# Attention scores of a vision transformer: two heads at a time on two row halves of TensorE

**Profile.** The page is one execution under the profiler, slowest core; times in us unless marked ns, Lnnn a source line. Parts: engine busy times, 40 slices in busy tenths (PEclk is TensorE's granted clock), DMA queues, the critical chain, the costliest instruction groups (busy, mean ns, idle before and its releaser), DMA issues.

```text
span 915.9 us, 20023 instructions
## 1 busy us (share of the span) xinstructions
PE 685.3 (75%) x6566; PEld 574.9 (63%) x6567; DVE 598.3 (65%) x1537; ACT 379.6 (41%) x1276; POOL 358.5 (39%) x514
## 2 busy tenths in 40 slices
PE   2358989899898989989898999999523888880000
PEld 1347778788787878878877888887422666660000
DVE  2666578777687786768778776856896555561222
ACT  1334537365473645637364564646001444340000
POOL 0112235253432634354263432312103655527885
PEclk9778899999999999999999999999755898895555
DMA  6220010111101011100111100000021443432333
GB/s 178 92 87 30 28 38 12 34 39 34 39 0 58 16 34 39 34 33 6 34 39 34 39 1 12 1 12 2 10 93 37 118 127 108 117 98 73 95 93 83
DMA packets 41520, 47.09 MB, mean 51 GB/s; under 512 B 9798, under 2 KB 35429, under 8 KB 41361
## 3 DMA queue, kind: packets, MB, share of 16 engines
q1 hardware_dynamic: 9494, 17.85, 6.1%
q0 software_dynamic: 10336, 12.17, 5.9%
q10 hardware_dynamic: 21659, 16.66, 5.8%
HBM read 34.58 MB, written 12.00 MB: 51 GB/s over the span
## 4 chain that ended last, share of the span: by engine, by line
PE 31%; issue 28%; POOL 19%; DVE 15%; DMA 3%; ACT 2%; POOLq 1%; SPq 1%; DVEq 0%; ACTq 0%
POOL qk L1698 5%; POOL arena L1557 5%; PE proj L448 5%; DVE xin L1060 4%; PE proj L450 4%; PE proj L449 4%; PE back L448 2%; PE back L449 2%; PE back L450 2%; PE front L531 2%; PE score L724 2%; PE front L448 1%; PE ptps L506 1%; DMA bs2row<-in_L_ffn_bs_dram 1%; PE front L449 1%
## 5 line engine op out<-in xcount | busy, mean ns | idle before, releaser
L821 ACT ACTIVATE arena<-score,negmax 111x111 f32<-111x111 f32 x352 | 119.6, 359 | 48.5 <-DVE negmax L1031 47.7
L1557 POOL TENSOR_TENSOR arena<-arena,rinv 111x444 f32<-111x444 f32 x88 | 81.6, 927 | 147.4 <-DVE rinv L1036 147.3
L448 PE MATMUL proj<-xnt,wqkv 128*128 128x222 f16 x352 | 96.1, 273 | 2.5 <-DVE xnt L1111 1.4
L450 PE MATMUL proj<-xnt,wqkv 128*128 128x222 f16 x352 | 95.7, 272 | 0.0
L449 PE MATMUL proj<-xnt,wqkv 128*128 128x222 f16 x352 | 95.5, 271 | 0.0
L810 ACT ACTIVATE qk<-proj 128x444 f16<-128x444 f32 x88 | 47.6, 541 | 81.5 <-PE proj L450 81.5
L821 ACT ACTIVATION_READ_ACCUMULATOR arena<-score,negmax 111x1 f32 x352 | 74.3, 211 | 0.0
L1021 DVE SCALAR_TENSOR_TENSOR qk<-proj,qk 128x444 f16<-128x444 f32 x88 | 53.9, 613 | 31.2 <-ACT qk L810 30.7
L828 ACT ACTIVATE arena<-ptps 111x444 f16<-111x444 f32 x88 | 48.2, 548 | 49.7 <-PE ptps L506 49.7
L1040 DVE SCALAR_TENSOR_TENSOR arena<-ptps,arena 111x444 f16<-111x444 f32 x88 | 54.4, 618 | 21.5 <-ACT arena L828 21.1
L1031 DVE TENSOR_REDUCE negmax<-score 111x4 f32<-111x444 f32 x88 | 53.3, 606 | 21.9 <-PE score L450 21.8
(11 more groups left out here) (257 smaller groups left out, 2430.7 us busy)
## 6 DMA issues: line engine op xcount, KB each, us to landing
xin<-in_x_dram SPq DMA_DIRECT2D x22, 324.0 KB
y_rows<-qk ACTq DMA_DIRECT2D x54, 128.0 KB, 2.5
pair<-in_L_ffn_We_dram ACTq DMA_DIRECT2D x24, 256.0 KB, 3.2
hrows<-in_L_attn_w_qkv_dram SPq DMA_DIRECT2D x4, 768.0 KB, 7.3
xf_rows<-xf ACTq DMA_DIRECT2D x11, 222.0 KB
out_dram<-hrows SPq DMA_DIRECT2D x30, 72.0 KB
wqkv<-in_L_ffn_be_dram SPq DMA_DIRECT2D x1, 2048.0 KB, 7.1
hrows<-in_L_attn_w_out_dram SPq DMA_DIRECT2D x2, 512.0 KB, 3.5
```

The lines of the kernel that those rows point to most:

```text
L448: pe.matmul(dst, lh[0], rh[0], start=first, stop=False, **kw)
L450: return pe.matmul(dst, lh[1], rh[0], start=False, stop=last, **kw)
L821: ins = nc.scalar.activation(probs[0:R, u % 3, j, :], score_ps[u % 2][0:R, j * R:(j + 1) * R], ACT.Exp, bias=negmax[0:R, u, j:j + 1], accu ...
L1557: Q.tensor_tensor(probs[0:R, u % 3], probs[0:R, u % 3], rinv[0:R, u, :].unsqueeze(2).to_broadcast([R, HU, R]), ALU.mult).then_inc(probs_re ...
```

**Starting point.**

| | us |
|---|---|
| median of 3 runs | 920.59 (916.66 to 924.15) |
| span of the profiled execution | 915.9 |
| TensorE matmuls busy | 685.3 (75%) |
| TensorE weight loads busy | 574.9 (63%) |
| VectorE busy | 598.3 (65%) |
| ScalarE busy | 379.6 (41%) |
| GpSimd busy | 358.5 (39%) |
| score products, three groups of 352 | 60.4, 60.3, 60.2 |
| exponentials (352) | 119.6 |

**Computes.**

```python
q, k, v = (qkv[0], qkv[1], qkv[2])
q = q * scale
sim = jnp.einsum('bhid,bhjd->bhij', q, k)
attn = jax.nn.softmax(sim, axis=-1)
out = jnp.einsum('bhij,bhjd->bhid', attn, v)
out = jnp.transpose(out, (0, 2, 1, 3)).reshape(b, n, DIM_INNER)
return out @ w_out
```

**Change tried.** TensorE no longer computes one unit after the other. It takes the units in pairs (even and odd heads of the same four chunks) and alternates between them with each product: one goes to rows 0 to 63 and the first bank, the next to rows 64 to 127 and the second bank. A pair waits for the exponentials of both units of the pair before. The number of products is the same. The second half of the loop body is written out in a new order on TensorE, ScalarE and VectorE; GpSimd is unchanged.

```diff
-            def scores(g, u):
-                t, half, par = u // 4, u // 2 % 2, u % 2
-                if u == 0:
+            def score_pair(g, w):
+
+                t, half = w // 2, w % 2
+                if w == 0:
                     pe.wait_ge(proj_lo, done(12, g, 7))
-                if not (isinstance(g, int) and g == 0 and u < 2):
-                    pe.wait_ge(exp_done, done(8, g, u - 2))
-                bk = score_ps[u % 2]
-                rows = slice(64 * par, 64 * par + 64)
-                pe.matmul(bk[0:R, 0:HU * R], maskl[rows, :], maskr[rows, :], start=True, stop=False)
+                if not (isinstance(g, int) and g == 0 and w == 0):
+                    pe.wait_ge(exp_done, done(8, g, 2 * w - 1))
+                ts = slice(t * R, (t + 1) * R)
+                rows = [slice(64 * par, 64 * par + 64) for par in range(2)]
+                for par in range(2):
+                    pe.matmul(score_ps[par][0:R, 0:HU * R], maskl[rows[par], :], maskr[rows[par], :], start=True, stop=False)
                 for j in range(HU):
                     ch = 4 * half + j
-                    ts = slice(t * R, (t + 1) * R)
-                    ins = mm3(bk[0:R, j * R:(j + 1) * R],
-                              (qk[rows, 0, ch, ts], qk[rows, 1, ch, ts]),
-                              (qk[rows, 0, KI + ch, ts], qk[rows, 1, KI + ch, ts]), False, j == HU - 1)
-                ins.then_inc(scores_ready, 1)
+                    for n, (l, r) in enumerate(((0, 0), (0, 1), (1, 0))):
+                        for par in range(2):
+                            ins = pe.matmul(score_ps[par][0:R, j * R:(j + 1) * R], qk[rows[par], l, ch, ts],
+                                            qk[rows[par], r, KI + ch, ts], start=False, stop=j == HU - 1 and n == 2)
+                            if j == HU - 1 and n == 2:
+                                ins.then_inc(scores_ready, 1)
...
+                score_pair(g, 1)
+                turn_probs(g, 0)
+                if not first:
+                    gate(g - 1)
+                    pe.wait_ge(proj_lo, done(12, g, 8))
+                    shared_hidden(g - 1, 0)
+                turn_probs(g, 1)
+                attend(g, 0)
+                if not first:
+                    pe.wait_ge(proj_lo, done(12, g, 9))
+                    shared_hidden(g - 1, 1)
+
+                score_pair(g, 2)
+                turn_probs(g, 2)
+                attend(g, 1)
+                project(g, 10)
+                turn_probs(g, 3)
+                attend(g, 2)
+                project(g, 11)
+
+                score_pair(g, 3)
+                turn_probs(g, 4)
+                attend(g, 3)
...
+                probs_hi(g, 2)
+                exps(g, 4)
+                attend_hi(g, 0)
+                if not first:
+                    shared_hi(g - 1, 0)
+                project_hi(g, 10)
+                probs_hi(g, 3)
+                exps(g, 5)
...
+                row_max(g, 2)
+                row_max(g, 3)
+                probs_lo(g, 0)
+                if not first:
+                    gate_out(g - 1)
+                row_inv(g, 2)
+                if not last:
+                    token_rows(g + 1)
+                if not first:
+                    shared_gate(g - 1, 0)
+                probs_lo(g, 1)
+                row_inv(g, 3)
+                if not last:
+                    token_moments(g + 1)
+                if not first:
+                    shared_gate(g - 1, 1)
+
+                row_max(g, 4)
+                row_max(g, 5)
+                probs_lo(g, 2)
+                attend_lo(g, 0)
+                row_inv(g, 4)
+                project_lo(g, 10)
+                probs_lo(g, 3)
...
```

More of the change, by code:

```diff
@@ L629, in body @@
                     embed(g + 1, 0)
-                scores(g, 0)
+                score_pair(g, 0)
                 project(g, 9)
@@ L633, in body @@
                     turn_xf(g - 1)
-                scores(g, 1)
                 if not last:
                     embed(g + 1, 1)
[L637 to L652, removed]
+                score_pair(g, 1)
[20 more added lines that the diff above has]
+                if not last:
+                    turn_rows(g + 1)
+                turn_probs(g, 5)
+                attend(g, 4)
+                if not first:
+                    shared_down(g - 1)
             pe.wait_ge(prep, PREP - 1)
@@ L904, in body @@
                 project_hi(g, 9)
+                exps(g, 1)
                 if not first:
                     xf_hi(g - 1)
[L907 to L920, removed]
+                probs_hi(g, 0)
+                exps(g, 2)
+                if not first:
+                    shared_tanh(g - 1, 0)
+                probs_hi(g, 1)
+                exps(g, 3)
+                if not first:
+                    shared_tanh(g - 1, 1)
+                probs_hi(g, 2)
[6 more added lines that the diff above has]
+                exps(g, 5)
+                if not first:
+                    shared_hi(g - 1, 1)
+                project_hi(g, 11)
+                probs_hi(g, 4)
+                exps(g, 6)
+                attend_hi(g, 1)
+                if not last:
+                    rows_hi(g + 1)
+                probs_hi(g, 5)
+                exps(g, 7)
             pixels_hi(0, 0, 0)
@@ L1296, in body @@
                 project_lo(g, 8)
-                row_max(g, 0)
                 if not last:
                     embed_out(g + 1, 0)
+                row_max(g, 0)
+                row_max(g, 1)
+                project_lo(g, 9)
+                if not last:
                     embed_moments(g + 1, 0)
                 row_inv(g, 0)
-                project_lo(g, 9)
                 if not first:
                     xf_lo(g - 1)
-                row_max(g, 1)
+                row_inv(g, 1)
                 if not last:
@@ L1308, in body @@
                     embed_moments(g + 1, 1)
[L1309 to L1336, removed]
@@ new lines, in body @@
+                row_max(g, 4)
[5 more added lines that the diff above has]
+                probs_lo(g, 3)
+                row_inv(g, 5)
+                if not last:
+                    for t in range(2):
+                        norm_rows(g + 1, t)
+                project_lo(g, 11)
+                if not first:
+                    for j in range(2):
+                        shared_lo(g - 1, j)
@@ L1338, in _ @@
+                row_max(g, 6)
+                row_max(g, 7)
+                probs_lo(g, 4)
+                attend_lo(g, 1)
+                row_inv(g, 6)
+                if not last:
+                    rows_lo(g + 1)
+                probs_lo(g, 5)
+                if not first:
+                    shared_add(g - 1)
             for t in range(2):
```

**Outcome.** New time over old: 1.0214, so slower.

The changed kernel takes 940.17 us (median of 4 runs, 936.1 to 940.76) against 920.0 us: ratio 1.0214, 95% interval 1.0178 to 1.0251. It is slower by about 20 us, or 2%. The prediction was 932 us, within 902 to 956.

What follows compares the result with a forecast made beforehand. TensorE was taken as the bound: full overlap saves about 40 us, waits cost 45 us, near 925 us; without overlap near 955 us. With partial overlap likeliest it predicted 932 us, 8 times in 10 between 902 and 956 us.

Steps and rivals of the forecast that it cites:

- The strongest rival: Score pairs on TensorE: each needs both banks free, so reordering ScalarE and VectorE only moves waits; 930 to 960 us.
- a partial overlap is likeliest: Score products on TensorE: the two row halves overlap partly; full overlap would save about 40 us over 11 passes.
- waits of about 4 us per pass, 45 us in all: TensorE waits from lost double buffering: about 2.7 us before the fourth pair and 1.5 us after it.
- The way to the other side: Halves overlap fully, a third of the waits is left: 40 us saved for 15, 896 us; faster by over 1%: 0.25.

**Why the prediction was right, and which terms were mis-sized.**

**The main cause.** TensorE did get its gain, and lost more than that to waits on the other engines; its lower clock came on top. Alternating between the two row halves cut a pair of score units from 1.9 to 0.95 us, 42 us over 44 pairs. But now eight heads come at once, both score banks have to be emptied before the next pair, and maxima, exponentials, normalisation and copies for a pair stand in the queues of VectorE, ScalarE and GpSimd behind other work. TensorE's waits for them rose from 1.6 to 44.7 us between 100 and 600 us; for all 11 passes that is some 53 us, an estimate (a pass takes about 56 us, so 9 of them lie in this stretch). The ten passes from the first to the last are 21.9 us longer in the profiled executions, nearly the whole difference of their spans (22.7 us). TensorE is idle there for 47.5 us more, against 38 us saved by 40 pairs: 9.5 us of the difference. The other 12 us or so go mostly to the clock, an estimate: its mean fell from 0.97 to 0.94, and a pass of the changed kernel at 0.94 takes 1.2 us more than one at 0.97.

**That it is the queues was shown by moving work in them.** TensorE's program was left as changed in these. With the second shared gate and the late low parts behind the row maxima on VectorE, the kernel took 920.64 us instead of 940.17; with the attention's copies ahead of the exponentials as well, 914.22 us; with GpSimd normalising before its side work, 908.59 us, 1.2% faster than the kernel before. Each step took away the wait that it was aimed at, but parts of it came back elsewhere: TensorE's new waits between 100 and 600 us were 44.7, 38.0, 27.7 and 30.4 us. At a granted clock of 0.97 a pass took 56.15 us in the changed kernel, 54.51, 53.26 and 53.62 us after one, two and three of these moves, and 54.39 us before the change. So the first two moves shorten a pass by themselves. The third does not: its gain is that more passes ran at a higher clock. What decides how often the clock falls in one order or another stays open.

**The strongest rival: a pair needs both banks free, and no order hides that.** It is half right. Pairing without alternating, in the old order of the other engines, costs 47 us (964.83 against 917.91 us), and with alternating the old order still takes 936.47 us, there with 29.5 us of direct waits of the scores for the exponentials. Both numbers hold a part of the clock: at 0.97 a pass takes 56.03 and 54.88 us in these two, against 54.39 us before. The rival is wrong in that the cost is not fixed: in the new order that direct wait is 2.1 us, and the three moves of work brought back 32 us, a part of them by the clock.

**Step "a partial overlap is likeliest": wrong.** From the pace of about 52 ns, which products with 16 moving columns nearly shared, it was left open whether the halves can share it. The 24 products of a pair take the time of twelve: each half keeps its pace, one product about every 52 ns, and two products, one in each half, start about 3 ns apart. The overlap is full, since the halves need not share the pace at all. The Trainium skill, in "TensorE: Matmul & The Clock Gate", section "Part 3: Packing small matmuls", says that matmuls in different row groups run at the same time; the trace agrees, with 0.95 us for a pair instead of 1.9. The Trainium skill gives in the same page, "TensorE: Matmul & The Clock Gate", section "Wait — 56ns, not 53.3ns?", about 25 ns as the shortest distance of two matmul starts; the trace does not agree, since the two products of a pair start about 3 ns apart, and 25 ns is only their average.

**Step "waits of about 4 us per pass, 45 us in all": the right mechanism, somewhat too small.** With full overlap the sum gave 925 us, and the kernel took 940 us. Of these 15 us the waits are about 8 (some 53 us by the estimate above instead of 45). The order of events was as foreseen: the maxima of the third pair start at 434.22 us, 2.4 us after its scores are issued, since gates and token moments are served first. The sum had waits before and after the fourth pair only. It left out that the second unit's transpose waits for GpSimd (1.03 us per pass), whose order wasn't changed: a bias row and the token scale stand in front. The rest is for the most part a term that the prediction put at nothing, the clock: behind waits of 1.01 and 0.83 us the products of the last projection went from 0.22 to 0.43 us apart, from the level of 2.4 GHz to that of 1.2 GHz. Two passes of the changed kernel (length, busy times, clock), and one of the kernel before:

```profile
134.88:191.03 56.15, 47.28 (x505) 40.43 (x505) 41.88 (x102) 28.83 (x100) 22.53 (x31) 0.97 0.10 31
191.03:248.36 57.33, 48.75 (x505) 41.04 (x505) 42.05 (x102) 28.93 (x100) 22.53 (x31) 0.94 0.09 30
```

```profile
406.38:460.77 54.39, 50.89 (x506) 43.75 (x505) 41.58 (x102) 28.82 (x100) 22.20 (x31) 0.97 0.10 31
```

At the same clock a pass is 1.8 us longer than before: TensorE is idle for 8.9 us of it instead of 3.5, and four pairs save 3.8 us. With the clock at 0.94 it is 2.9 us longer, so the clock takes 1.2 us of such a pass. Four of the ten passes are such ones, and in the last three the kernel before ran at the full clock (1.00) and the changed one did not. Over all passes the clock's part is by these estimates about as large as that of the waits beyond the gain.

**The way to the other side** (a full overlap with only a third of the waits, 896 us) did not happen in the changed kernel, but the three moves went that way and reached 908.59 us.

**That 932 us came near 940 us was partly luck.** An overlap that was taken too small made the forecast too slow; waits that were a little too small and a clock that was left out made it too fast. The direction rested on waits that take back the gain, and that was right: they took all of it and about 10 us more. The other half of the slowdown, the clock's, was not foreseen.

**What to carry to other kernels.**

Where an engine that is nearly always busy is made faster, count what it hands over at once and what it needs back before it can go on; the gain is real only if the engines behind it serve the hand-over first. After such a change, read the waits of the relieved engine by what released them, go to that engine's timeline, and look at what stood in front in its queue: here, work that wasn't urgent could be moved behind. Then compare passes at the same granted clock, since a clock that falls more or less often can hide or feign what a move has brought. The Trainium skill says in "TensorEngine Tiling (Array Packing)", section "PSUM Bottleneck", that packing speeds up TensorE and not the emptying of PSUM; the trace agrees: reading the maxima of a unit out of its bank takes VectorE 0.61 us before and after, while TensorE's part of a pair fell from 1.9 to 0.95 us.

**What was not expected of the hardware.**

Even when the two units of a pair run one after the other, the second unit's mask product, on the other 64 rows and in the other bank, starts at 432.32 us ahead of the last three of the first unit's twelve products, which stand before it in the program, and runs beside them; the pair takes 1.60 instead of 1.9 us. So a neighbour on the other half of the rows and in the other bank is enough for a part of the overlap, without alternating each product. Which of the two counts, rows or bank, was not separated.
